# One adaptive-layernorm transformer layer on one core: routed results in rows of their own, diagonal maxima in pieces of their own, a projection in float16 halves, and weight splitting on GpSimd

## The chip, the cores and the metric

The kernel runs on one core of a Trainium2 chip. The metric is the device time of one execution in microseconds (us). Five engines work side by side, each through its own list of instructions in order: PE (matrix products, with its weight loads shown as PEld), DVE, ACT, POOL (GpSimd) and SP, which here only issues transfers. They meet through semaphores, and the order of each list is fixed in the program.

## The reference, cut to what matters

`x` has 8 batches of 1024 tokens with 256 features, all in float32. Per batch:

```
h = layernorm(x) * (1 + ca) + sa
q, k, v = h @ w_qkv                          (16 heads of 16 features)
x = x + ga * (softmax(causal(q k / 16)) v @ w_o)
h = layernorm(x) * (1 + cb) + sb
shared = (silu(h @ w1.T) * (h @ w2.T)) @ w3.T      (1024 hidden)
gates = sigmoid(h @ router.T), kept for the best 2 of 8 experts
routed = sum over the 2 of gate * expert(h)        (256 hidden each)
out = x + gb * (shared + routed)
```

The softmax needs the largest causal score of each row first, which is subtracted.

## The kernel before, in words

**Stages.** Work on attention and on the shared feed-forward part is woven together, batch by batch: while batch b runs attention, batch b-1 runs its projection with `w_o`, its second layernorm, its routing and its shared part. Five written-out orders in `ORDER_OF` say in which order the steps go: "first" (b = 0), "second" (b = 1), "loop" (b = 2 to 6), "last" (b = 7) and "end". Every engine walks the same list and takes the steps that concern it, so an engine's own order follows from this text, and `BANK_OF` says which of the 8 PSUM banks each step takes. A step waits for the one that had its bank before (`was_read`).

**Maxima** (steps `max:g:p`, `shifts:g`). A batch has 4 groups of heads, each with 2 pairs, and each pair needs all causal scores once for their row maxima. These are cut into 9 chunks of two 512-wide halves (`MAX_CHUNKS`): `max_rows` (L1763) writes a chunk with PE into two PSUM banks, `maxima` has DVE read it. Four of the nine are reduced by one `tensor_reduce` (L1265). The other five hold blocks on the diagonal, where the mask has to be added before the maximum: each piece of each half takes one `tensor_tensor_reduce` with the mask (L1271), 16 for a pair, each of which the trace shows as a custom instruction and a read of its accumulator. `shifts` (L1281 to L1284) joins the maxima of a row.

**Scores and values** (`scores:t`, `values:u`). 80 units a batch. PE computes a unit's scores (L1787), ACT their exponentials (L1081) into a ring of `RING` = 8 buffers, POOL zeroes what lies above the diagonal in the 32 diagonal units (L895, `select`), and PE multiplies with `v` (L1809). An exponential waits for the values of the unit 8 before it. ACT copies a finished sum (L1071), PE turns it (L1817), DVE normalises it into `o_tok` (L1292, L1294).

**Projection** (`ot`, `op`, `rest`). PE turns all of `o_tok` in float32 (`ot`, L1725 with `o_tok`), ACT copies the two halves to `feat` (L1155), and PE multiplies with `w_o` in float32 (L1895). Other products (q, k, v, router, shared and expert weights) already work on float16 high and low halves, three products for one; the v product is L1749.

**Weights** (`share:n`, in "first" only). 12 units of weights (4 shared, 8 experts) are loaded one after another into two buffers; ACT writes the high half scaled by 64 (L1092), DVE the low half (L1590), and the experts' halves go back to memory.

**Routing.** Each token's row (its two float16 halves, scores and own number) is written by an indirect transfer of POOL to the list of each of its two experts (L940). In "end" 71 tiles of 256 listed rows are worked off: SP loads the rows turned (L704) and their scores and numbers (L706), PE, ACT, DVE and POOL compute (L1848, L1133, L1478, L1140, L1483, L1859, L1490), and `add_tile` (L958) adds the result to the tokens' rows in memory by two indirect transfers with addition. Two sums, `sum0` and `sum1`, take turns, so a tile waits for the transfers of the tile two before it. `sum0` begins with the shared result (`store`), the rest with zeros that SP writes in "first" (`zero`, 11 transfers from L785 on). The final output of each half batch is (sum0 + sum1) * gb (`make_out`, L1498 and L1500); the last batch takes its shared part from `norm` (`own`, L1507, L1517, L1519).

## Time and profile before

| | us |
|---|---|
| median of the 3 runs (1962.32 to 1963.7) | 1962.77 |
| the profiled execution | 1956.23 |
| its span, first to last instruction | 1954.3 |
| PE busy | 1791.2 |
| DVE busy | 1584.1 |
| ACT busy | 992.4 |
| POOL busy | 821.8 |

The profiled execution took 1.9 us outside its span, and lies 6.5 us (0.33%) under the median. Busy times of an engine leave overlaps of its own instructions out; the sum over groups of rows does not. The granted clock is given as a share of 2.4 GHz.

### The profile page before, as it was taken

The numbers are of one execution on the slowest core, as the hardware profiler recorded it, in microseconds if no ns is written. First come the engines' busy times: TensorE is split into PE (matmuls) and PEld (weight loads), VectorE is DVE, ScalarE is ACT, GpSimd is POOL, SyncE is SP. The second block draws the span as 40 slices with busy tenths as digits, with TensorE's granted clock in tenths as the row PEclk, the third lists the DMA queues.
The fourth block names the chain that finished last, engine by engine and source line by source line (L and its number), as shares of the span: only waits on it lengthen the run. The fifth ranks groups of instructions, "written<-read, shape, count | busy, mean of one in ns | idle before, by whom it ended". The sixth has DMA issues, their size and how long they took to land. (4 is left out here: it accounts for less than half of the span.)

```text
span 1954.3 us, 46385 instructions
## 1 busy us (share of the span) xinstructions
PE 1791.2 (92%) x17118; PEld 1029.8 (53%) x17118; DVE 1584.1 (81%) x4431; ACT 992.4 (51%) x1330; POOL 821.8 (42%) x825
## 2 busy tenths in 40 slices
PE   5688889999999999999999999999999999899986
PEld 2233435445555454545454555455545777778664
DVE  7999979888988898788778888988997386665665
ACT  1467565655656565556555655566565433223321
POOL 1012144234324442444243433443244288877654
PEclk8688999999999999999999999999999999999998
DMA  4244521202121312121112121221113589999897
GB/s 140 87 164 139 219 71 38 83 10 76 40 55 47 89 32 53 48 88 36 60 36 83 34 62 39 83 50 51 29 51 121 144 123 147 150 167 132 184 276 226
DMA packets 219450, 183.99 MB, mean 94 GB/s; under 512 B 142544, under 2 KB 190168, under 8 KB 218080
## 3 DMA queue, kind: packets, MB, share of 16 engines
q1 hardware_dynamic: 192448, 144.77, 28.9%
q0 software_dynamic: 26592, 36.00, 9.9%
q8 instruction: 143, 2.34, 0.5%
q14 instruction: 75, 0.61, 0.1%
q10 hardware_dynamic: 192, 0.26, 0.1%
HBM read 57.82 MB, written 70.44 MB: 66 GB/s over the span
## 5 line engine op out<-in xcount | busy, mean ns | idle before, releaser
L1081 ACT ACTIVATE arena<-pair 128x1024 f32<-128x1024 f32 (+1 forms) x640 | 574.0, 939 | 265.6 <-PE pair L1787 263.3
L1271 DVE CUSTOM_DVE_ANT_0 pair<-pair,mask 128x512 f32<-128x512 f32 (+3 forms) x1024 | 472.3, 520 | 51.3 <-PE pair L1763 49.7
L1824 PE MATMUL pair<-feat_parts,ffn_sb 128*128 128x512 f16 x1536 | 382.3, 385 | 9.6 <-DMA feat_parts<-rows 9.3
L895 POOL TENSOR_SCALAR_AFFINE_SELECT arena<-arena 128x512 f32<-128x512 f32 x256 | 164.0, 656 | 510.7 <-ACT arena L1081 510.3
L1265 DVE TENSOR_REDUCE max_part<-pair 128x2 f32<-128x1024 f32 x256 | 312.4, 1220 | 23.3 <-PE pair L1763 22.0
L1809 PE MATMUL pair<-arena,v_sb 128*32 128x256 f32 (+1 forms) x5120 | 316.8, 372 | 11.0 <-POOL arena L895 7.8
L958 POOL DMA_INDIRECT sum<-arena,feat x142 | 231.4, 1630 | 79.6 <-issue 37.4
L1763 PE MATMUL pair<-arena 48*128 48x512 f16 (+3 forms) x1536 | 210.7, 342 | 40.4 <-DVE max_part L1271 11.5
L1787 PE MATMUL pair<-arena 50*128 50x256 f16 (+1 forms) x2560 | 215.5, 268 | 21.2 <-ACT arena L1081 6.4
L964 POOL TENSOR_TENSOR hidden<-silu_h,hidden 128x512 f16<-128x512 f32 x128 | 151.9, 1200 | 188.3 <-ACT hidden L1114 188.0
L1824 PEld LDWEIGHTS pair<-feat_parts,ffn_sb 128*128 128x128 f16 x1536 | 133.9, 98 | 180.0 <-issue 38.3
L1809 PEld LDWEIGHTS pair<-arena,v_sb 128*32 128x32 f32 x5120 | 142.4, 112 | 139.5 <-issue 60.8
L1848 PE MATMUL pair<-parts,arena 128*128 128x256 f16 x1704 | 202.1, 276 | 13.6 <-DVE arena L1490 8.8
L1848 PEld LDWEIGHTS pair<-parts,arena 128*128 x1704 | 165.8, 99 | 44.2 <-issue 19.0
L1868 PE MATMUL pair<-ffn_sb,hidden 128*128 128x256 f16 x1536 | 182.9, 273 | 1.4 <-POOL hidden L964 1.3
L1787 PEld LDWEIGHTS pair<-arena 50*128 50x128 f16 x2560 | 89.9, 95 | 158.5 <-issue 52.5
L1868 PEld LDWEIGHTS pair<-ffn_sb,hidden 128*128 128x128 f16 x1536 | 144.0, 98 | 37.0 <-issue 15.5
L940 POOL DMA_INDIRECT lists<-rows,slot_now x128 | 127.2, 994 | 58.9 <-issue 32.1
L1763 PEld LDWEIGHTS pair<-arena 48*128 48x128 f16 x1536 | 63.3, 95 | 166.5 <-ACT arena L1081 46.4
L1271 DVE DVE_READ_ACCUMULATOR2_ANT max_part<- 128x1 f32 x1024 | 144.8, 141 | 0.0
L1103 ACT ACTIVATE silu_h<-pair 128x512 f32<-128x512 f32 x112 | 66.8, 596 | 114.1 <-PE pair L1824 108.6
L1133 ACT ACTIVATE arena<-pair 128x512 f32<-128x512 f32 x71 | 42.2, 595 | 141.9 <-PE pair L1848 141.2
(204 smaller groups left out, 2134.4 us busy)
## 6 DMA issues: line engine op xcount, KB each, us to landing
arena<-parts SPq DMA_DIRECT2D x380, 64.0 KB, 2.3
sum<-feat_parts SPq DMA_DIRECT2D x9, 1024.0 KB, 7.2
rows<-x SPq DMA_DIRECT2D x8, 1024.0 KB, 5.6
x_sb<-x SPq DMA_DIRECT2D x16, 512.0 KB, 5.4
sum<-norm SPq DMA_DIRECT2D x14, 512.0 KB, 3.2
ffn_parts<-hidden SPq DMA_DIRECT2D x8, 768.0 KB, 4.3
arena<-ffn_parts SPq DMA_DIRECT2D x8, 768.0 KB, 6.2
x_sb<-ffn_w SPq DMA_DIRECT2D x6, 768.0 KB, 5.8
```

Source lines behind the costliest of these rows:

```text
L895: gp.affine_select(p, p, [[0, GH], [1, P]], ALU.is_ge, 0.0, 0, -1).then_inc(masked, 1)
L958: gp.indirect_dma_start(sum_dram[i % 2], bass.IndirectOffsetOnAxis(ap=tile_id[i % 8][:, t:t + 1], axis=0), tile_out[i % 4][:, t, :], None, ...
L964: gp.tensor_tensor(hidden[:, 1, k % 8, :], silu_h[:, k % 2, :], hidden[:, 0, k % 8, :], ALU.subtract).then_inc(hidden_low, 1)
L1081: sc.activation(to[:, :, lo:QC], of[:, :, lo:QC], ACT.Exp, scale=SCALE / QK_SCALE ** 2).then_inc(exp_done, 1)
L1265: vec.tensor_reduce(max_part[:, :, i, col:col + 1].rearrange("p s n -> p (s n)"), of, AX.X, ALU.max).then_inc(max_read, 1)
L1271: last = vec.tensor_tensor_reduce(scored, scored, mask[:, 512 - nk:], scale=1.0, scalar=NEG, op0=ALU.add, op1=ALU.max, accum_out=max_part[ ...
L1763: last = mm(to[:, 512 * s + at:512 * s + at + nk], q_stack[r, g, i, qt * P:(qt + 1) * P], k_stack[r, g, i, k0:k0 + nk], start=True, stop=True)
L1787: last = mm(to[:, at + lo:at + QC], k_stack[r, g, i, kt * P:(kt + 1) * P], q_stack[r, g, i, QC * c + lo:QC * (c + 1)], start=True, stop=True)
L1809: last = mm(to[32 * j:32 * j + 32, lo:QC], v_sb[:, kt, h:h + 32], probs[:, u % RING, at + lo:at + QC], start=(kt == 0), stop=(kt == 2 * c ...
L1824: last = mm(to[:, 0:512], w_up[s][W_PART[i]][:, f, m * RH + h * P:m * RH + (h + 1) * P], feat_parts[:, A_PART[i], f, c * 512:(c + 1) * 512 ...
L1848: last = mm(to[:, 512 * h + ROWS * m:512 * h + ROWS * (m + 1)], weights(W_PART[x] * UW + f * 2 * RH + m * RH + h * P, P), tile_feat[i % 4] ...
L1868: last = mm(to[:, 0:D], hidden[:, A_PART[i], j, t * P:(t + 1) * P], w_down[j // 2][W_PART[i]][:, j % 2, :], start=(i == 0 and j == 0), sto ...
```

## The change

Four things change, and with them all five written-out orders, the bank lists, the groups' places in the chunks, and some addresses.

1. **Diagonal maxima.** `MAX_CHUNKS` is cut anew: the 8 diagonal blocks of a pair fill two chunks (numbers 1 and 5, `DIAG_AT`) as 128-wide pieces, the other seven hold none. A chunk without them is reduced by one `tensor_reduce` that writes one maximum for each of its sub-blocks; `KEPT` = 5 places a row. A diagonal chunk is copied by ACT from PSUM to one of three buffers (`copy_max`), masked there by POOL (`select_max`) and reduced by DVE (`diag_max`). The buffers come out of the ring, which falls from 8 to 5.
2. **Projection.** `o_tok` is split into float16 halves by ACT and POOL, two tiles at a time (step `osp:c`, four a batch), turned by SP's transposing transfers (`turn_o`, two a step), and multiplied with float16 halves of `w_o` (48 products a batch).
3. **Weights.** POOL scales a loaded unit in place and later makes its low half; ACT still makes the high one; DVE has no part in it.
4. **Routed results.** Each token has two rows in `slots`, one for each choice; a tile's result is written there without addition (row number 2 * token, plus 1 where the tile's expert is the token's first choice). The shared part goes to `base`. No zeros are written. POOL now waits for the transfers of the tile just before. An output is (slot0 + slot1 + base) * gb.

```
-RING = 8
+RING = 5
+ARENA = 8
 MAX_CHUNKS = (
-    (((3, 0, 512, 0),), 24),
-    (((7, 0, 512, 0),), 28),
-    (((7, 512, 512, 0),), 29),
-    (((5, 0, 512, 0),), 14),
-    (((0, 0, 128, 0), (2, 0, 384, 128)), 3),
-    (((6, 0, 512, 0),), 16),
-    (((1, 0, 256, 0), (5, 512, 256, 256)), 10),
-    (((4, 0, 512, 0),), 21),
-    (((6, 512, 384, 0), (4, 512, 128, 384)), 17),
+    (((7, 0, 512, 0),), 0, 1, 512),
+    (((7, 896, 128, 0), (5, 640, 128, 128), (6, 768, 128, 256), (4, 512, 128, 384)), 1, 10, 128),
+    (((6, 0, 512, 0),), 20, 1, 512),
+    (((7, 512, 384, 0), (1, 0, 128, 384)), 2, 1, 128),
+    (((5, 0, 512, 0),), 10, 1, 512),
+    (((1, 128, 128, 0), (3, 384, 128, 128), (2, 256, 128, 256), (0, 0, 128, 384)), 9, 10, 128),
+    (((4, 0, 512, 0),), 30, 1, 512),
+    (((6, 512, 256, 0), (2, 0, 256, 256)), 22, 3, 256),
+    (((5, 512, 128, 0), (3, 0, 384, 128)), 14, 1, 128),
 )
+DIAG_AT = (1, 5)
...
+            def select_max(b, g, p):
+                n = at_diag(b, g, p)
+                pool.wait_ge(diag_copied, n)
+                some = copy_of(n).rearrange("p (q n) -> p q n", n=P)
+                gp.affine_select(some, some, [[0, 2 * 4], [-1, P]], ALU.is_ge, NEG, 0, 1).then_inc(diag_masked, 1)
...
+            def copy_max(b, v, g, p):
+                n = at_diag(b, g, p)
+                if past(n - COPIES):
+                    act.wait_ge(diag_read, n - COPIES)
+                act.wait_ge(max_full, at_max(b, g, p))
+                sc.activation(copy_of(n), buffer_of(v, ("max", g, p))[:, 0:1024], ACT.Copy).then_inc(diag_copied, 1)
...
+            def diag_max(b, g, p):
+                n = at_diag(b, g, p)
+                dve.wait_ge(diag_masked, n)
+                kept(g, p, copy_of(n).rearrange("p (s q n) -> p s q n", s=2, n=P)[:, :, :, 0:P]).then_inc(diag_read, 1)
...
+            def turn_o(f, c):
+                sp.wait_ge(o_low, f * O_SPLIT + c + 1)
+                sp.wait_ge(feat1_low, at_half(min(f + 1, B - 1), 1))
+                if past(f):
+                    sp.wait_ge(op_full, at_half(f - 1, 1))
+                for t in range(2 * c, 2 * c + 2):
+                    sp.dma_start_transpose(o_feat[:, :, :, t * P:(t + 1) * P].rearrange("p a f n -> p (a f) n"),
+                                           rows16[:, t, 0:2 * D]).then_inc(o_in[c // 2], 16)
...
+            def share_scaled(n):
+                pool.wait_ge(stage_in[n % 2], 16 * (n // 2 + 1))
+                gp.tensor_scalar(stage[n % 2], stage[n % 2], W_SCALE, None, ALU.mult).then_inc(w_scaled, 1)
+
+            def share_low(n):
+                pool.wait_ge(w_high, n + 1)
+                to = ffn_sb[:, n, :, :] if n < NS else expert_sb[n % 2]
+                gp.tensor_tensor(to[:, 1, :], stage[n % 2], to[:, 0, :], ALU.subtract).then_inc(w_low, 1)
...
             def add_tile(i):
 
-                pool.wait_ge(part_done, 16 * 2 * B)
-                pool.wait_ge(zeroed, ZEROED)
                 pool.wait_ge(y_ready, at_tile(i))
-                if i >= 2:
-                    sums_of(pool, i - 2)
+                if i >= 1:
+                    sums_of(pool, i - 1)
                 for t in range(RT):
-                    gp.indirect_dma_start(sum_dram[i % 2], bass.IndirectOffsetOnAxis(ap=tile_id[i % 8][:, t:t + 1], axis=0),
-                                          tile_out[i % 4][:, t, :], None, compute_op=ALU.add).then_inc(added[i % 2], 16)
+                    gp.indirect_dma_start(slot_dram, bass.IndirectOffsetOnAxis(ap=tile_id[i % 8][:, t:t + 1], axis=0),
+                                          tile_out[i % 4][:, t, :], None).then_inc(added[i % 4], 16)
```

## Rows read from the trace of the kernel before

**Rows 1.** The page, busy time of each engine over the whole span.
```profile
PE 1791.2 (92%) x17118; PEld 1029.8 (53%) x17118; DVE 1584.1 (81%) x4431; ACT 992.4 (51%) x1330; POOL 821.8 (42%) x825
```

**Rows 2.** Busy time by stretch of the span; the second line names the columns.
```profile
core 0: us, PE busy (x) PEld busy (x) DVE busy (x) ACT busy (x) POOL busy (x), PEclk, DMA share, GB/s
60.00:243.81 183.81, 153.38 (x1502) 67.80 (x1502) 169.99 (x467) 117.29 (x135) 29.84 (x42) 0.85 0.49 162
243.81:418.59 174.78, 160.68 (x1622) 78.00 (x1619) 148.64 (x437) 104.35 (x139) 69.54 (x78) 0.98 0.21 56
607.87:1369.80 761.93, 731.09 (x7289) 388.99 (x7288) 656.57 (x1940) 442.87 (x587) 292.81 (x326) 0.99 0.20 55
```

**Rows 3.** DVE alone, same stretches: first L1271, then L1265, then L1590.
```profile
60.00:243.81 183.81, 74.08 (x310) 0.85 0.49 162
607.87:1369.80 761.93, 245.03 (x1026) 0.99 0.20 55
...
60.00:243.81 183.81, 46.38 (x38) 0.85 0.49 162
607.87:1369.80 761.93, 156.97 (x129) 0.99 0.20 55
...
60.00:243.81 183.81, 20.97 (x12) 0.85 0.49 162
```

**Rows 4.** DVE groups of whole span: count, busy us, mean ns of one, idle before.
```profile
L1265 DVE TENSOR_REDUCE max_part<-pair 128x2 f32<-128x1024 f32 x256 | 312.4, 1220 | 23.3 <-PE pair L1763 22.0
L1453 DVE TENSOR_REDUCE feat<-v_sb 128x30 f32<-128x480 f32 x1 | 0.7, 653 | 0.0
```

**Rows 5.** PE groups from 607.87 to 1369.8 us, four batches of "loop".
```profile
L1895 PE MATMUL pair<-wo_sb,feat 128*128 128x256 f32 x128 | 29.8, 386 | 0.0
L1749 PE MATMUL pair<-wv_sb,feat 128*128 128x256 f16 x192 | 21.6, 273 | 0.0
L1725 PE MATMUL pair<-ident,o_tok 128*128 128x128 f32 x77 | 11.8, 306 | 0.0
```

**Rows 6.** PE in order of time: start, us, what, count; two maxima chunks, then one.
```profile
804.51 0.39 PE L1763 MATMUL pair<-arena 48*128 48x512 f16 x2
...
82.95 0.39 PE L1763 MATMUL pair<-arena 48*128 48x128 f16 x4 [0.41 <-DVE max_part L1265]
```

**Rows 7.** ACT and POOL groups of the whole span, nearest to the new instructions.
```profile
L1155 ACT ACTIVATE feat<-pair 128x1024 f32<-128x1024 f32 x16 | 16.2, 1024 | 20.1 <-PE pair L1725 20.1
L1114 ACT ACTIVATE hidden<-silu_h 128x512 f16<-128x512 f32 x128 | 78.2, 629 | 16.3 <-DVE silu_h L1312 16.2
L895 POOL TENSOR_SCALAR_AFFINE_SELECT arena<-arena 128x512 f32<-128x512 f32 x256 | 164.0, 656 | 510.7 <-ACT arena L1081 510.3
L964 POOL TENSOR_TENSOR hidden<-silu_h,hidden 128x512 f16<-128x512 f32 x128 | 151.9, 1200 | 188.3 <-ACT hidden L1114 188.0
```

**Rows 8.** Waits from 607.87 to 1369.8 us: total us, times, longest.
```profile
PEld pair L1787 <- DVE max_part L1271: 10.7, 30, 0.4
...
PEld pair L1809 <- POOL arena L895: 7.4, 6, 2.0
```

**Rows 9.** POOL's indirect transfers: both groups, then the first and last start of L958.
```profile
L958 POOL DMA_INDIRECT sum<-arena,feat x142 | 231.4, 1630 | 79.6 <-issue 37.4 <-DVE arena L1490 30.4 <-DMA sum<-arena,feat 11.6
L940 POOL DMA_INDIRECT lists<-rows,slot_now x128 | 127.2, 994 | 58.9 <-issue 32.1 <-DVE slot_now L1398 26.2 <-DMA sum<-arena,feat 0.3
...
L958 POOL DMA_INDIRECT sum<-arena,feat x142: 1539/1547/2587, 1561.6 to 1931.0; - x142
```

**Rows 10.** POOL in order of time: a tile's second transfer, the first two tiles later.
```profile
1875.41 1.54 POOL L958 DMA_INDIRECT sum<-arena,feat  x1 [0.30 <-issue]
...
1884.28 2.56 POOL L958 DMA_INDIRECT sum<-arena,feat  x1 [3.63 <-DMA sum<-arena,feat]
```

**Rows 11.** One stretch in order of time, DVE and POOL side by side.
```profile
1903.35 1.98 DVE L1483 TENSOR_TENSOR arena<-arena 128x512 f16<-128x512 f32 x1 [0.16 <-ACT arena L1140]
...
1903.04 1.73 POOL L964 TENSOR_TENSOR hidden<-silu_h,hidden 128x512 f16<-128x512 f32 x1
```

More of the change, by code:

```diff
@@ L374, in adaln_layer @@
     gb_dram = nc.dram_tensor("gb", [1, B * D], F32).ap()
-    sum_dram = [nc.dram_tensor(f"sum{p}", [B * T + ROWS, D], F32).ap() for p in range(2)]
+    base_dram = nc.dram_tensor("base", [B * T, D], F32).ap()
+    slot_dram = nc.dram_tensor("slots", [TOPK * (B * T + ROWS), D], F32).ap()
     list_dram = nc.dram_tensor("lists", [LIST_ROWS, RW // 2], F32).ap()
@@ L613, in sums_of @@
         def sums_of(engine, i):
-            engine.wait_ge(added[i % 2], (i // 2 + 1) * ADDED)
+            engine.wait_ge(added[i % 4], (i // 4 + 1) * ADDED)
         ADDED = 16 * RT
@@ L667, in turn_rows @@
                 sp.wait_ge(row_low, at_half(f, h))
-                if v == "second" and h == 0:
-                    sp.wait_ge(zeroed, ZEROED)
                 if past(f):
@@ L1011, in _ @@
             norm1_inverse(0)
[L1013 to L1014 removed]
+            gp.tensor_copy(row_at[:, :, :], ids[:, :, :]).then_inc(placed, 1)
+            pool.wait_ge(placed, 1)
+            split_wo()
+            for p in range(MAXES):
+                if OF_DIAG[p]:
+                    select_max(0, 0, p)
             batch(0, "first")
@@ L1174, in batch @@
                         part_hi(b if at[0] >= EARLY else b + 1, v, at[0])
-                    elif kind == "share":
+                    elif kind == "share" and at[0] < UNITS_OF_W:
                         share(at[0])
@@ L1186, in _ @@
             part_hi(0, "start", 1)
+            for p in range(MAXES):
+                if OF_DIAG[p]:
+                    copy_max(0, "start", 0, p)
             shift_copy(0, "start", 0)
@@ L1361, in route @@
                 t = slice(4 * h, 4 * h + 4)
-                some, top = choice[:, t, :], peak[:, t]
+                some = choice[:, t, :]
                 def wide(a):
@@ L1647, in _ @@
             for p in range(MAXES):
-                maxima(0, "start", 0, p)
+                if not OF_DIAG[p]:
+                    maxima(0, "start", 0, p)
+                elif p > DIAG_AT[0]:
+                    diag_max(0, 0, max(q for q in range(p) if OF_DIAG[q]))
+            diag_max(0, 0, max(p for p in range(MAXES) if OF_DIAG[p]))
             shifts(0, 0, 0)
```

648 lines of the change are left out of this document (346 added, 302 removed).

## The prediction

> **What bounds the kernel now.** I read the page first, then busy time by stretch, then the groups of single engines, then waits and order of time. Over the whole span PE is busy 92%, DVE 81% [rows 1]; that mean hides three regimes. In the stretch 60 to 243.81 us ("first") DVE is busy 170.0 of 183.8 us, 92%, and PE only 153.4, at a granted clock of 0.85, which mixes the levels 1.2 and 2.4 GHz after PE had waited; here DVE sets the pace [rows 2]. In the four batches from 607.87 to 1369.8 us ("loop", 190.5 us each) PE is busy 731.1 of 761.9 us, 96%, DVE 86%, ACT 58%, POOL 38%: PE sets the pace and DVE is a close second [rows 2]. In "end" 71 tiles follow each other at a mean of 5.28 us: the first and the last of their 142 indirect transfers start 369.4 us apart, and 369.4/70 = 5.28 [rows 9].
>
> **The maxima.** DVE spends 245.0 us on the masked pieces and 157.0 us on plain reductions in four loop batches, 100.5 us a batch, overlaps left out [rows 3]. After it there are 72 reductions a batch. A plain one moves as many elements as now, 1.22 us [rows 4]. The 16 of a batch that read a masked copy have no row of their size: scaled from the 480-element one, 0.653 us, they would take 1.39 us; nothing in the trace excludes that a buffer is read faster than PSUM, and 0.61 us, half the plain one, is my lower bound. I take 1.22 us, the row with the same size [rows 4]. So 72 x 1.22 = 87.8 us, 12.7 us a batch less on DVE (10 to 22).
> PE writes the same columns in 36 matmuls for a pair of heads instead of 24. A chunk of four matmuls took 0.39 us, just as one of two [rows 6]. So the lower bound is nothing; the upper is 96 more matmuls a batch at that chunk's 0.1 us each, 9.6 us. I take 1 us a batch, nearest to the rows of equal chunks.
> ACT gets 16 copies of 1024 at 1.02 us, 16.4 us a batch; POOL 16 masks of 1024, twice the 0.656 us of a 512 one, 21.0 us [rows 7]. ACT then stands at 110.7 + 16.4 = 127 us of 190 a batch, POOL at 73.2 + 21.0 = 94. Both stay under PE, and PE's bank is free as soon as ACT has copied. What they can cost is lateness: an exponential queued behind a copy that waits for its buffer, a diagonal unit's zeroing behind a mask that waits for its copy. PE's weight loads waited for the zeroing 7.4 us in all four batches [rows 8]; tripled, that is 15 us more, 4 us a batch, the upper bound; nothing is the lower.
> The ring of 5 costs at most when an exponential waits for the values five units before. A unit takes 190.5/80 = 2.4 us, so it has 12 us; exponential, zeroing and product need about 2.5. I cost it at nothing; its cover goes where POOL is blocked some 9 us, as by eight indirect list transfers in a row, 8 x 0.994 [rows 9].
>
> **The projection**, once for each of the 8 batches. Removed from PE: 29.8/4 = 7.45 us of float32 products and 16 turns at 11.8/77 = 0.153 us, 2.45 us; added: 48 float16 products at 21.6/192 = 0.1125 us, 5.4 us [rows 5]. Net 4.5 us less on PE. The bounds are 3.5 and 5, since busy times of neighbours overlap. ACT loses two copies of 1.02 us and gets four of 512 at 0.63; POOL gets four subtractions at 1.2 us [rows 7]; both are beside PE. SP issues 8 more transposing transfers a batch and waits for the low halves ahead of each two; behind them in its list stand the next q and k transfers. PE has other listed work meanwhile, so I cost it at nothing; uncovered, some 3 us a batch.
>
> **The weights**, in "first" only. DVE loses 21.0 us [rows 3]. POOL gets 12 scalings of 1536, three times the 512-wide mask's 0.656, 1.97 us, and 12 subtractions at three times 1.2, 3.6 us: 67 us [rows 7] on top of 29.8 and 21 of 183.8, or 64%. ACT's part is the same. A zeroing may queue 5.6 us behind a pair of these, within the ring's 12.
>
> **The routed results.** The 11 zero transfers of "first" go; they are on no engine's path. An issue falls from 1.63 us to, by the list transfers, 0.994 us [rows 9], 90 us less on POOL for 142, mostly hidden. But a tile now waits for the transfers of the tile just before. Their landing has no row without addition. With addition and late in the run, a tile's second transfer, issued until 1876.95 us, was waited for until 1884.28, 7.3 us [rows 10]; 71 tiles at 5.28 us mostly went without such a wait, as 11.6 us in all show [rows 9]. Two issues with their 0.3 us gap [rows 10] are 2.3 us; so at 5.28 us a tile there is room for a landing of 3.0 us. I take that it fits, cost 0, with a bound of 10 us less and 70 us more. Outputs need a third addition and a third 512 KB load each half batch; DVE has 1.2 us for it, and the last loads are listed behind more shared work than now. Cost 1.5 us.
>
> **The sum**, against the profiled 1956.2 us. "First": DVE, the pace, loses 12.7 + 21.0 = 33.7 us; ACT at 134 and PE at 153, part of it at the lower clock, are next, so I take two thirds, 22 us. "Second", five "loop" and "last": PE loses 4.5 and gains 1; a DVE lighter by 12.7 us ends some of the waits of PE's loads for maxima, of which one row alone is 10.7 us in four batches [rows 8], worth 2; lateness of ACT and POOL costs 0.5. That is 5 us each, 35 us for seven. "End": 4.5 for its projection against 1.5, 3 us. In all 60 us, giving 1896. The median lies 6.5 us above the profiled run, so I predict 1903.
>
> **Two rules against the trace.** Beside a POOL subtraction of 1.73 us instead of its mean of 1.20, a DVE operation on two buffers in SBUF took 1.98 us [rows 7, 11]. The Trainium skill (Perfetto Trace Analysis, Optimizing Scalar/DVE Operations) says that GpSimd and DVE share a read port, so that moving work between them may not help. The trace agrees for that pair; the reductions that read PSUM are the bulk of what stays, so I charge nothing in the loop. By the rule alone, the 67 us moved in "first" would come back as DVE waits and the 22 us would shrink to about 8, 1917 in all.
>
> PE's weight loads are busy 389.0 of 761.9 us, 51%, though its products show 96% [rows 2]. The Trainium skill (Perfetto Trace Analysis, Identifying the Most-Contended Engine) says that matmul busy time is no good measure of PE's headroom and that the weight loads' share is. By it PE would have room and DVE's relief would be worth more; that is rival C.
>
> **The rivals.**
> A, slower: **the tail bound by its own results.** If a plain row transfer lands in 4.0 us, a tile's chain on POOL is 2.3 + 4.0 = 6.3 us, 1.0 us over 5.28, and 71 tiles cost 72 us: 1903 + 72 = 1975. It decides from a landing of 3.0 us; at 3.8 it eats the whole gain. For it: the 7.3 us seen. Against: hardly any waiting for landings in all, and POOL's shorter issue. 10%.
> B, **the loop gives nothing**: PE is paced by more, smaller pieces, POOL's masks and the short ring, and the projection's saving is eaten. Then "first" and "end" alone count: 1963 - 25 = 1938. For it: PE's idle time is 31 us in four batches, so little is to be had. Against: the projection's work truly goes. 22%.
> C, **DVE's relief is worth more**: PE's busy time holds stalls, and the loop falls by 10 us a batch; with 33 for "first" and 10 for "end", 1963 - 113 = 1850. For it: the weight loads' 51%. 18%.
> D, **the new orders cancel it** everywhere and nothing moves: 1962. 5%.
>
> **The numbers.** My forecast, 1903, has 45%. The range is 1855 to 1950: it holds the forecast with its bounds, B, and C for the better part, and leaves out A, D and C's far half, some 20%. Faster by over 0.2% (4 us, about what a measurement can tell here): forecast, B and C, 85%. Within 0.2%: 5%, D. Slower: A, 10%.
>
> **What would show it.** Right: "first" near 162 us with DVE near 136 us busy; a loop batch near 185.5 us, DVE near 151 us, POOL near 99; 48 short products a batch for `w_o`; POOL's transfers at about 1.0 us each. Wrong: POOL waiting for landings between tiles at 6 us or more (A); loop batches of 190 us with PE waiting for zeroing or exponentials (B); loop batches under 182 us (C).

## The result: slower by 3%, and the profile after

The changed kernel takes 2020.98 us (median of 8 runs, 2015.58 to 2027.49) beside 1962.64 us of the kernel before on the same chip: a ratio of 1.0294, 95% interval 1.0269 to 1.0318, some 58 us lost where 60 were to be won. The profiled execution took 2019.22 us; its span is 2017.5, 63.2 us more than that of before.

The page of the changed kernel, busy time of each engine and the groups that are new (columns as in [rows 1, 4]):

```profile
PE 1799.9 (89%) x17886; PEld 1014.4 (50%) x17886; DVE 1517.9 (75%) x2705; ACT 1110.0 (55%) x1474; POOL 1003.5 (50%) x1026
...
L1361 DVE TENSOR_REDUCE max_part<-pair 128x2 f32<-128x1024 f32 (+2 forms) x448 | 535.4, 1219 | 99.5 <-PE pair L1857 96.6
...
L940 POOL TENSOR_SCALAR_AFFINE_SELECT arena<-arena 128x1024 f32<-128x1024 f32 x128 | 140.5, 1097 | 112.3 <-ACT arena L1144 112.2
...
L1144 ACT ACTIVATE arena<-pair 128x1024 f32<-128x1024 f32 x128 | 131.3, 1026 | 55.4 <-PE pair L1857 51.8
L1361 DVE TENSOR_REDUCE max_part<-arena 128x8 f32<-128x1024 f32 x128 | 155.0, 1211 | 7.2 <-POOL arena L940 7.1
```

Nearly every unit price was met: 1.22 and 1.21 us for the two reductions, 1.03 for a copy, 1.10 for a mask (1.31 was charged), 0.96 for an issue at the median. DVE fell from 81% to 75%. Most of the work was priced rightly; the time was not.

The stretches of [rows 2] are cut at a step of POOL, its move of the last heads' v rows. In the new orders this step stands elsewhere: in "second" ahead of the first products with `w_o` and in "last" behind them, each the other way round than before. A stretch that begins or ends there holds different work in the two kernels. So "first" is shown for comparison with runs of the same order alone:

```profile
60.00:241.80 181.80, 148.83 (x1552) 64.72 (x1556) 129.53 (x176) 131.54 (x153) 130.17 (x85) 0.82 0.37 112
```

A fairer mark is PE's first product for v (L1749 before, L1843 after), the v mark. In "loop" both orders list the same counts of scores, values, maxima and shared products ahead of it. From the first batch of "loop" to the fifth, before and then after (columns as in [rows 2]):

```profile
576.80:1338.90 762.10, 729.56 (x7274) 387.78 (x7273) 655.61 (x1938) 441.52 (x584) 292.80 (x324) 0.99 0.20 55
...
578.50:1329.90 751.40, 721.56 (x7658) 372.11 (x7657) 626.52 (x1073) 500.27 (x656) 387.08 (x412) 0.99 0.23 61
```

Four loop batches take 751.4 us where they took 762.1: 10.7 us less, with 8.0 us less of PE's busy time and 29.1 us less of DVE's. In four runs below that leave this loop as it is they take 749.9 to 755.2 us, and in two that leave the loop of before as it is 759.3 and 759.9, so most of the gain is real. In "first" the same mark, with one chunk of maxima more ahead of it, comes 7.6 us later than before:

```profile
196.18 2.58 PE L1749 MATMUL pair<-wv_sb,feat 128*128 128x256 f16 x22
...
203.78 2.47 PE L1843 MATMUL pair<-wv_sb,feat 128*128 128x256 f16 x19
```

The clean mark for the whole of attention is the first routed transfer.

The routed transfers of the changed kernel (L1026): the whole run, then the middle of the stage, then its end, where the output loads run beside them:

```profile
L1026 POOL DMA_INDIRECT slots<-arena,feat x142: 954/960/1961, 1558.1 to 1979.2; - x142
its engine sat idle before it (us, times) until:
  DVE arena L1590: 104.2, 30
  DMA slots<-arena,feat: 103.1, 32
...
DMA to landing us min/median/max: 2.4/3.2/8.5
...
DVE arena L1590 <- DMA slots<-arena,feat: 67.2, 24, 8.4
...
L1026 POOL DMA_INDIRECT slots<-arena,feat x63: 954/958/1366, 1682.7 to 1849.8; - x63
...
DMA to landing us min/median/max: 2.4/2.8/4.5
...
L1026 POOL DMA_INDIRECT slots<-arena,feat x36: 954/961/1961, 1849.8 to 1979.2; - x36
...
DMA to landing us min/median/max: 2.4/5.5/8.5
```

With [rows 9] this splits the 63.2 us. Up to the first routed transfer the change is 3.5 us ahead (1558.1 against 1561.6). From the first to the last it takes 421.1 us against 369.4, 51.7 more. From there to the end of the span it takes 38.3 against 23.3, 15.0 more. So attention as a whole gave almost nothing: the 7.6 us lost in "first" are made good in "second" and the loop, and some 5.5 us of the loop's gain are lost again in "last" (9.0 us ahead at the mark of 1329.9, 3.5 at the first transfer). The routed stage and the end lost the rest. POOL waits 103.1 us for landings where it waited 11.6 [rows 9], and DVE, which must not overwrite a result that is still being sent, 67.2 us where it waited 18.4.

What the waits cost shows on PE. The stage from the first transfer to the last, before and then after:

```profile
1561.60:1931.00 369.40, 337.67 (x2816) 270.25 (x2815) 243.40 (x554) 105.67 (x175) 278.15 (x185) 0.99 0.97 173
...
1558.10:1979.20 421.10, 347.90 (x2822) 274.42 (x2820) 253.23 (x579) 103.04 (x171) 187.20 (x186) 0.94 0.66 167
```

Before, PE was busy 91% of this stage, so POOL's shorter issues had little to give there, though its busy time fell by 91 us. After, PE is idle 73.2 us instead of 31.7, and nearly as many products take 10.2 us more, at a granted clock that fell from 0.99 to 0.94 (a mix of the levels 1.2 and 2.4 GHz, after PE had waited). Together these are the 51.7 us.

How one tile's chain looks, POOL of the changed kernel in order of time:

```profile
1750.48 0.96 POOL L1026 DMA_INDIRECT slots<-arena,feat  x1 [3.29 <-DMA slots<-arena,feat]
1751.74 0.96 POOL L1026 DMA_INDIRECT slots<-arena,feat  x1 [0.31 <-issue]
1756.45 0.96 POOL L1026 DMA_INDIRECT slots<-arena,feat  x1 [3.76 <-DMA slots<-arena,feat]
```

Two issues and a wait of 3.76 us make 5.97 us a tile. In the kernel before the same part of the run went at 4.1 us a tile, with 62 transfers from 1679.1 to 1804.2 us:

```profile
L958 POOL DMA_INDIRECT sum<-arena,feat x62: 1539/1543/2005, 1679.1 to 1804.2; - x62
```

Once the wait is late, it reaches PE through POOL's list. The longest stall, the changed kernel in order of time, POOL, then ACT, then PE:

```profile
1898.02 0.95 POOL L1026 DMA_INDIRECT slots<-arena,feat  x1 [6.46 <-DMA slots<-arena,feat]
...
1905.22 0.96 POOL L1026 DMA_INDIRECT slots<-arena,feat  x1 [4.99 <-DMA slots<-arena,feat]
...
1907.47 1.16 POOL L1032 TENSOR_TENSOR hidden<-silu_h,hidden 128x512 f16<-128x512 f32 x1
...
1908.66 0.60 ACT L1189 ACTIVATE silu_h<-pair 128x512 f32<-128x512 f32 x1 [23.78 <-POOL hidden L1032]
...
1909.40 1.89 PE L1942 MATMUL pair<-parts,arena 128*128 128x256 f16 x8 [19.67 <-ACT silu_h L1189]
```

The low half of a shared unit (L1032) stands in POOL's list behind tiles that wait 6.5 and 5.0 us for landings. ACT waits 23.78 us for it, and PE 19.67 us for ACT.

### The profile page after: what moved, and what is told of

It is laid out like the page before. It is cut to its first block and busy times, and to the rows that moved or that the text cites. A ratio compares the mean times of both kernels' runs of the same rounds, so it can differ in the third digit from the quotient of the medians.

```text
span 2017.5 us, 46837 instructions
## 1 busy us (share of the span) xinstructions
PE 1799.9 (89%) x17886; PEld 1014.4 (50%) x17886; DVE 1517.9 (75%) x2705; ACT 1110.0 (55%) x1474; POOL 1003.5 (50%) x1026
## 5 line engine op out<-in xcount | busy, mean ns | idle before, releaser
L1361 DVE TENSOR_REDUCE max_part<-pair 128x2 f32<-128x1024 f32 (+2 forms) x448 | 535.4, 1219 | 99.5 <-PE pair L1857 96.6
L1903 PE MATMUL pair<-arena,v_sb 128*32 128x256 f32 (+1 forms) x5120 | 338.8, 377 | 5.4 <-POOL arena L934 3.0
L1026 POOL DMA_INDIRECT slots<-arena,feat x142 | 144.5, 1018 | 237.6 <-DVE arena L1590 104.2
L1857 PE MATMUL pair<-arena 48*128 48x128 f16 (+3 forms) x2304 | 212.8, 284 | 42.6 <-DVE max_part L1361 13.4
L1942 PE MATMUL pair<-parts,arena 128*128 128x256 f16 x1704 | 210.6, 284 | 41.4 <-ACT silu_h L1189 19.7
L1032 POOL TENSOR_TENSOR hidden<-silu_h,hidden 128x512 f16<-128x512 f32 x128 | 148.3, 1161 | 150.8 <-ACT hidden L1202 150.3
L1903 PEld LDWEIGHTS pair<-arena,v_sb 128*32 128x32 f32 x5120 | 130.3, 111 | 140.4 <-issue 78.2
L940 POOL TENSOR_SCALAR_AFFINE_SELECT arena<-arena 128x1024 f32<-128x1024 f32 x128 | 140.5, 1097 | 112.3 <-ACT arena L1144 112.2
L1857 PEld LDWEIGHTS pair<-arena 48*128 48x128 f16 x2304 | 82.6, 97 | 173.8 <-issue 55.1
L1962 PEld LDWEIGHTS pair<-ffn_sb,hidden 128*128 128x128 f16 x1536 | 145.4, 98 | 38.5 <-issue 14.1
L1144 ACT ACTIVATE arena<-pair 128x1024 f32<-128x1024 f32 x128 | 131.3, 1026 | 55.4 <-PE pair L1857 51.8
L1361 DVE TENSOR_REDUCE max_part<-arena 128x8 f32<-128x1024 f32 x128 | 155.0, 1211 | 7.2 <-POOL arena L940 7.1
```

The lines of the kernel that those rows point to most:

```text
L940: gp.affine_select(some, some, [[0, 2 * 4], [-1, P]], ALU.is_ge, NEG, 0, 1).then_inc(diag_masked, 1)
L1026: gp.indirect_dma_start(slot_dram, bass.IndirectOffsetOnAxis(ap=tile_id[i % 8][:, t:t + 1], axis=0), tile_out[i % 4][:, t, :], None).then_ ...
L1032: gp.tensor_tensor(hidden[:, 1, k % 8, :], silu_h[:, k % 2, :], hidden[:, 0, k % 8, :], ALU.subtract).then_inc(hidden_low, 1)
L1361: return vec.tensor_reduce(to, of, AX.X, ALU.max)
L1857: last = mm(to[:, 512 * s + at:512 * s + at + nk], q_stack[r, g, i, qt * P:(qt + 1) * P], k_stack[r, g, i, k0:k0 + nk], start=True, stop=True)
L1903: last = mm(to[32 * j:32 * j + 32, lo:QC], v_sb[:, kt, h:h + 32], probs[:, u % RING, at + lo:at + QC], start=(kt == 0), stop=(kt == 2 * c ...
```

## The experiments

Medians are given with the ratio to the kernel before, measured on the same chip, and its 95% interval. Runs that edit the changed kernel are to be held against its 1.0294.

**The wait for the tile before.** The first run takes it away by giving the tiles other tensors, the second puts it into the kernel before, and the third asks how much slack is needed.

```
-                if i >= 1:
-                    sums_of(pool, i - 1)
+                if i >= 4:
+                    sums_of(pool, i - 4)
...
-                    gp.indirect_dma_start(slot_dram, ...
+                    gp.indirect_dma_start(slots_of[i % 4], ...
...
-                sp.dma_start(both[c], of[:, half_rows(m), :, :]).then_inc(sums_in[c], 16)
+                of = x[m % B].rearrange("(p t k) d -> p t k d", p=P, k=TOPK)
+                sp.dma_start(both[c], of).then_inc(sums_in[c], 16)
```

> The changed kernel with four result tensors instead of one: tile i writes tensor i mod 4 and waits for tile i-4 instead of i-1. The output stage loads rows of x, in the same shapes and sizes, in place of the routed results (the sum therefore leaves the routed part out). Theory 1 (the wait of each tile for the landing of the tile before sets the routed stage, 2.2 us for the two issues and 2.5 to 6 us of landing): the 142 routed transfers take 365 to 385 us from first to last as in the kernel before (369) instead of 421, and the whole run 1960 to 1980 us. Theory 2 (the extra loads of the base and the longer output work set the routed stage, the wait only follows): at most 15 us come back, 2005 us or more.

Measured: 1964.31 us, 1.0010 (0.9982 to 1.0037). The routed transfers of this run:

```profile
L1027 POOL DMA_INDIRECT slots<-arena,feat x142: 955/963/2000, 1556.8 to 1925.6; - x142
...
POOL slots L1027 <- DVE arena L1591: 125.3, 38, 11.2
```

368.8 us from first to last, and among POOL's waits none for a landing: theory 1. Loads of the same size, the base's and those of x in place of the results, and the longer output work are still in this kernel, so theory 2 falls. The run ends 54 us earlier than the changed kernel's span (1963.4 against 2017.5), and 37.8 us still follow the last routed transfer.

```
-                if i >= 2:
-                    sums_of(pool, i - 2)
+                if i >= 1:
+                    sums_of(pool, i - 1)
```

> The kernel before, with one thing changed: a tile waits for the landing of tile i-1 instead of i-2 before it issues its accumulating transfers; nothing else moves. Theory 1 (own landing): two issues of 1.63 us and the pauses around them, then a landing of 2.5 us or more, come to 6.2 us or more per tile against 5.2 on average before, so at least 60 us are lost, 2020 us or more. Theory 2: the wait fits in the room that the other engines leave, 1962 to 1975 us.

Measured: 2117.73 us, 1.0798 (1.0761 to 1.0834), some 155 us lost by this one line: theory 1.

```profile
L958 POOL DMA_INDIRECT sum<-arena,feat x142: 1540/1546/2438, 1562.8 to 2089.5; - x142
...
POOL sum L958 <- DMA sum<-arena,feat: 192.6, 57, 8.7
...
DMA to landing us min/median/max: 3.6/3.9/8.8
```

The transfers take 526.7 us, 157.3 more than before and 7.5 a tile. A transfer with addition lands in 3.9 us at the median, a plain one of the change in 3.2. With the same wait the change's transfers lose 51.7 us instead of 157.3, so its shorter issue and landing seem to have helped, but they could not pay for the wait.

Whether the change needs this wait at all was not tried. Each of a token's two rows is written by one tile alone, so the tokens' rows do not ask for it; no run takes the wait away with a single tensor.

The first edit with two tensors (`slots_of[i % 2]`) and this wait:

```
-                if i >= 1:
-                    sums_of(pool, i - 1)
+                if i >= 2:
+                    sums_of(pool, i - 2)
```

> As the run with four result tensors (outputs add rows of x in place of the routed results, so the routed part is left out of them), but with two tensors and a wait for tile i-2. If one tile of slack is all that was missing: 1960 to 1972 us, no worse than four tensors by more than 6 us. If the landings of 5 us and more under the output loads need more than one tile of slack: the first 55 tiles as with four tensors, the last 16 slower, 1975 to 1990 us.

Measured: 1964.73 us, 1.0021 (0.9998 to 1.0044), transfers from 1556.5 to 1925.4 us, 5.4 us of waits for landings in all: the first of the two cases. One tile of slack is enough, even under the output loads.

The shared piece of the stall moved forward, on POOL alone (`hid_first` is a new helper that sorts POOL's own list):

```
-                for kind, *at in WORK[v]:
+                for kind, *at in hid_first(WORK[v]) if v == "end" else WORK[v]:
...
+        while x[0] == "hid" and m > n - 3 and own[m - 1][0] == "ty":
+            m -= 1
```

> The changed kernel with one thing moved: in the last stage GpSimd makes the low half of a shared unit's hidden rows ahead of up to two tiles' transfers that stood before it in its order. Theory 1a (the stall of 20 us at 1889 us, and smaller ones, come from this piece standing in GpSimd's order behind tiles that wait for landings): 15 to 25 us are won, 1996 to 2006 us. Theory 1b (the chain of landings goes on through the stall, so the tiles end no earlier): at most 6 us won, 2014 to 2022 us.

Measured: 2039.87 us, 1.0365 (1.0317 to 1.0413): no gain, a miss of both theories. That it is slower than the change is not shown: the intervals touch, the four runs spread from 2020.86 to 2045.67, and in the profile 14 of the 26 us more lie ahead of the first routed transfer (1572.2 against 1558.1), where the program is the changed kernel's own. POOL waits less for landings, and more for DVE, and it now stands in front of the shared pieces:

```profile
POOL slots L1036 <- DVE arena L1600: 124.0, 33, 8.3
POOL slots L1036 <- DMA slots<-arena,feat: 80.0, 28, 7.1
...
POOL hidden L1042 <- ACT hidden L1212: 18.8, 8, 6.1
```

So the stall looks like a symptom: turning entries of the list round did not mend a list with one wait too many.

**The projection alone.** The kernel before, its `ot` steps replaced by four `osp` steps (as in the change), first placed right after `raw:-1` and where `ot:0` stood, then both groups where `ot:0` and `ot:1` stood.

```
-                            for i in range(NF):
-                                last = mm(to[...], feat[:, i, ...], wo_sb[:, i, :], ...
+                            for x in range(len(W_PART)):
+                                for i in range(NF):
+                                    last = mm(to[...], o_feat[:, A_PART[x], i, ...], wo_sb[:, W_PART[x], i, :], ...
```

> The kernel before with only the output projection in float16 halves (no transposes of the attention's output on TensorE, 8 matmuls of half the time per row tile), everything else as before. Theory A (TensorE at 96% in the loop is the bound, as the prediction had it): 4.5 us in each of seven stages and the end, 1925 to 1935 us. Theory B (what TensorE gives back is eaten by waits for the scores' and maxima's readers): 1950 to 1965 us. Theory C (the freed time is real here, and in the change it was the smaller maxima matmuls and their waits that ate it): nearer 1930 than 1955.

Measured: 2009.78 us, 1.0245 (1.0216 to 1.0273), slower, and outside all three ranges. One row of ACT's waits in its four loop batches tells why:

```profile
ACT rows L1176 <- DMA lists<-rows,slot_now: 29.8, 4, 7.5
```

The split writes into the rows that the list transfers of the batch before still read, so ACT, and behind it everything, stands 7.5 us in each batch. It tells nothing of the projection, so it was placed later:

> The kernel before with only the projection in float16 halves, as in the earlier run of this kind, but with the four pieces of the split placed where the kernel before had its two groups of transposes, so some 10 us later, when the rows they share a buffer with have been listed. The earlier placement held ScalarE for 7.5 us in each batch (its wait for the listed rows), and TensorE for 8.5 us. If that placement was all that was wrong with it: 7 to 9 us come back in each of seven stages and the 4.5 us show, 1925 to 1945 us. If the freed time is eaten by other waits: 1950 to 1965 us. If the split itself (ScalarE, GpSimd and the transposes on the queue) is what costs: 1975 us or more.

Measured: 1974.12 us, 1.0065 (1.0042 to 1.0088), between the second and the third range. The stall is gone (36 us came back), but no gain shows: the loop batches take 190 to 192 us, as before, and POOL's first mark comes 5 us later. From v mark to v mark four batches take 763.2 us (before 762.1), though PE is busy 718.0 us in them instead of 729.6. Here 11.5 us less of PE were worth nothing. That the split's own work on ACT, POOL and SP ate them is not excluded by this run; the halved projection below has no such work.

**Where "first" went.** The weights' scale and low halves back to ACT and DVE in the changed kernel, and alone onto POOL in the kernel before:

```
-                act.wait_ge(w_scaled, n + 1)
+                act.wait_ge(stage_in[n % 2], 16 * (n // 2 + 1))
...
+                    elif kind == "share" and at[0] >= 1:
+                        n = at[0] - 1
+                        dve.wait_ge(w_high, n + 1)
+                        to = ffn_sb[:, n, :, :] if n < NS else expert_sb[n % 2]
+                        vec.scalar_tensor_tensor(to[:, 1, :], stage[n % 2], W_SCALE, to[:, 0, :], ALU.mult, ALU.subtract).then_inc(w_low, 1)
```

> The changed kernel with the scale of the weights back on ScalarE and their low halves back on VectorE, at the places of the order where the change has them on GpSimd. Theory P (in the first stage the masks wait behind the weights on GpSimd, so relieved VectorE gains nothing): the first stage gets shorter by 5 us or more, 2008 to 2016 us. Theory Q (the first stage is bound by the chain scores, exponentials and values at the lower clock, whoever makes the weights): within 4 us of the changed kernel, 2017 to 2025 us. Theory R (VectorE is again the bound): longer by 10 us or more.

Measured: 2012.61 us, 1.0261 (1.0227 to 1.0295). The interval overlaps that of the change; in the profile the first stretch, cut in the same order, is 8.4 us shorter (173.4 against 181.8), the size that theory P wanted. But more than the masks waited: in that stretch of the change DVE waits 6.6 us for masks, and ACT 12.0 us for POOL's scalings ahead of the high halves. This run has neither wait.

```
+                    elif kind == "share":
+                        share_scaled(at[0])
+                        share_low(at[0])
...
-                    elif kind == "share":
-                        n = at[0]
-                        dve.wait_ge(w_high, n + 1)
```

> The kernel before with the scale and the low halves of the weights on GpSimd, at the places of its own order, and nothing else. It takes 21 us from VectorE in the first stage, where VectorE was 92% busy, and gives GpSimd 67 us by the estimate. Theory A (VectorE paces that stage, the prediction's term): the first stage 10 to 20 us shorter, 1942 to 1952 us. Theory P (the masks of the exponentials queue behind 5.6 us pieces on GpSimd and the gain is lost): 1958 to 1968 us. Theory S (buffers shared by GpSimd and VectorE slow VectorE's other work as well): over 1970 us.

Measured: 1997.63 us, 1.0188 (1.0157 to 1.0219), some 37 us lost. POOL's groups in its first 300 us:

```profile
L934 POOL TENSOR_SCALAR x_sb<-x_sb 128x1536 f32<-128x1536 f32 x6 | 24.5, 4091 | 0.2
...
L939 POOL TENSOR_TENSOR hidden<-norm,hidden 128x1536 f16<-128x1536 f32 x4 | 12.4, 3102 | 6.4 <-ACT hidden L1104 6.4
```

A scaling takes 4.09 us where 1.97 was charged; the low half 3.10, where 3.6 was. In this run POOL also stands still for ACT's high half between the two, which the change avoids by making the low half one step later, so the 37 us are not the change's own cost. The time is in theory S's range, but not for its reason: ACT waits 38.5 us for the scalings, while the same DVE operations are only some 6 us longer in all. Both runs agree on the sign: here GpSimd was the wrong place for this work.

The ring alone, in the changed kernel:

```
-RING = 5
+RING = 6
...
-COPIES = 3
+COPIES = 2
```

> The changed kernel with six buffers of exponentials instead of five and two copies of diagonal blocks instead of three (the room is shared). If the ring of five costs in the loop: the exponentials wait less and each batch is shorter by 1 us or more, 2004 to 2014 us. If not: within 4 us of the changed kernel, 2017 to 2025 us. If the third copy was what kept the maxima from waiting: slower, 2025 to 2040 us.

Measured: 2026.37 us, 1.0325 (1.0294 to 1.0356), not to be told from the change, though it lies at the edge of the third case. A sixth buffer, paid for with the third copy, gained nothing that shows; the two were not separated.

**What the loop responds to.** Four edits of the kernel before and two pairs of them. First the maxima without their mask:

```
-                for _, _, nk, at in pieces:
-                    for s in range(2):
-                        scored, to = of[:, s, at:at + nk], col + at // P
-                        last = vec.tensor_tensor_reduce(scored, scored, mask[:, 512 - nk:], ...
+                nk = 512 if len(pieces) == 1 else P
+                to = max_part[:, :, i, col:col + 512 // nk]
+                vec.tensor_reduce(to, of.rearrange("p s (q n) -> p s q n", n=nk), AX.X, ALU.max).then_inc(max_read, 1)
```

> The kernel before with the maxima taken over the whole chunk, the masked triangle of the diagonal blocks with it (any bound above the row's scores may be subtracted ahead of the exponentials): 72 plain reductions of 1.22 us a batch on VectorE and no masked pieces. That is the change's relief of VectorE, 12 us a batch, without its copies on ScalarE, its masks on GpSimd, its smaller matmuls and its shorter ring. Theory A (VectorE paces the first stage and ends some of TensorE's waits in the loop, as predicted): 10 us of the first stage and 2 of each other batch, 1934 to 1942 us. Theory B (the loop is held by TensorE, relief of VectorE is worth nothing there): only the first stage, 1948 to 1956 us. Theory C (VectorE's relief is worth most): 6 us or more in every batch, under 1920 us.

Measured: 1950.39 us, 0.9946 (0.9926 to 0.9966), 11 us faster than the kernel before. "First", "second" and four loop batches, in the order of the kernel before and so to be held against [rows 2]:

```profile
60.00:236.90 176.90, 148.00 (x1500) 65.34 (x1498) 155.05 (x202) 117.19 (x135) 29.75 (x42) 0.87 0.50 168
236.90:405.50 168.60, 158.66 (x1622) 77.06 (x1619) 137.61 (x243) 103.88 (x139) 69.61 (x78) 0.99 0.22 58
598.30:1358.70 760.40, 730.40 (x7293) 389.00 (x7292) 618.64 (x1074) 443.33 (x587) 292.66 (x325) 0.99 0.20 55
```

The first two stretches are 6.9 and 6.2 us shorter. The loop lost 38 us of DVE's busy time and 1.5 us of its own: theory B for the loop, though "second" gained too.

> The kernel before with one of the two products of each output projection left out (the output lacks that half): TensorE has 16 float32 matmuls of 0.23 us less in each batch, 3.6 us, nothing else moves. Theory A (at 96% TensorE's work is the time): 3.6 us in each of seven batches and the end, 1930 to 1938 us. Theory B (other engines fill the gap, TensorE merely waits longer for the maxima's and scores' readers): 1952 to 1962 us.

> The two last edits together: maxima without the mask and half of the projection left out. If the two engines take turns as the bound, so that neither relief alone is worth its size: more than the sum of the two single gains by 10 us or more. If each counts by itself: the sum of the two within 5 us.

> The kernel before with both products of each projection made twice (the second pair overwrites the first, the output is the same): TensorE has 32 float32 matmuls more in each batch, 7.2 us. If TensorE's work is the time from there on: 7 us in each of seven batches and the end, 2010 to 2020 us. If the gaps take up part of it, as they kept part of what was taken away: 1970 to 2000 us.

```
-                            for i in range(NF):
+                            for i in range(1):
```

In the doubled projection that line is `for i in (0, 1, 0, 1):`. Measured: half the projection 1957.63 us, 0.9989 (0.9968 to 1.0011), no difference; both reliefs 1940.51, 0.9906 (0.9879 to 0.9934); projection twice 2014.97, 1.0270 (1.0247 to 1.0294). Four loop batches of the halved and of the doubled projection:

```profile
609.10:1366.00 756.90, 717.49 (x7225) 374.47 (x7224) 656.40 (x1940) 443.30 (x587) 289.11 (x325) 0.99 0.20 55
```

```profile
624.40:1413.10 788.70, 759.42 (x7417) 414.11 (x7416) 656.62 (x1940) 442.85 (x587) 292.48 (x325) 0.99 0.19 53
```

PE's busy time of 731.09 us fell by 13.6 and the time by 5.0; it rose by 28.3 and the time rose by 26.8. Work added to PE is paid almost in full (the first theory of that run). Of work taken away about a third returned here, and too little in the whole run to measure (theory B). The two reliefs together gained 21 us, their sum is 14: between the two cases of that run, and with these intervals no proof that they help each other. Their four loop batches take 754.1 us, 7.8 less than before, not far from the change's 10.7.

```
-                    if kind == "scores" and is_diag(at[0]):
-                        select(b, at[0])
...
-                if is_diag(u % SLOTS):
-                    pe.wait_ge(masked, b * DIAGS + masks_to(u))
-                else:
-                    pe.wait_ge(exp_done, at_unit(b, u))
+                pe.wait_ge(exp_done, at_unit(b, u))
```

> The kernel before without GpSimd's zeroing of the future half of the diagonal exponentials (that masking is left out of the output); the value products of the 32 diagonal units of a batch wait for the exponentials alone. Theory L (the loop is held by the chain from scores over exponentials and zeroing to value products, so that work taken from TensorE or VectorE returns only in part): each batch 2 us or more shorter, 1930 to 1948 us. Theory E (TensorE's own work sets the loop and the half projection was only too small to see): 1955 to 1965 us.

> Both: no zeroing of the diagonal exponentials, and one of the two products of the projection left out (both are missing from the output). Theory L: the 3.6 us a batch that the half projection alone did not return come back once the chain is shorter, 20 us or more below the run without zeroing alone. Theory E: the same small difference as between the half projection and the kernel before, at most 8 us.

Measured: 1951.58 us, 0.9954 (0.9938 to 0.9970), and 1945.44 us, 0.9912 (0.9892 to 0.9932). Without the zeroing, four loop batches took 750.5 us, 11.4 less, so the chain from exponentials to value products does hold part of the loop; the whole run, 8 us faster, lies between the ranges of both theories. The halved projection on top gained only some 6 us more, where theory L wanted 20: theory E's range, though the first run had spoken against E.

## Why the prediction was wrong

It forecast 1903 us with 45% and gave slower by the routed stage's own results, rival A, 10%. Rival A's mechanism is what happened, and beside it attention gave next to nothing, as in rival B.

1. **"I take that it fits, cost 0"** (the routed results) is the step that failed first. The room of 3.0 us was worked out from 5.28 us a tile, a mean over 71 tiles in which PE sometimes worked on other things. Where tiles follow each other closely the rows give 4.1 us, so the room was 4.1 - 2.3 = 1.8 us against a landing of 2.8 us, and late in the run 5.5. Removing the wait brought back the transfers' 369 us; adding it to the kernel before made them 157 us longer. The stage's 51.7 us lie inside the bound "70 us more". Rival A had the mechanism, but its "3.0 us" from which it decides was wrong: in mid-stage landings took 2.8 us, less than that, and tiles still waited. That its 72 us come near the measured 51.7 is luck, for they rest on a landing of 4.0 us throughout and on the mean of 5.28. Its 1975 was also laid on a forecast whose other gains did not come.
2. **"That is 5 us each, 35 us for seven"** was mis-sized. A loop batch gave 2.7 us (10.7 in four), and between the mark in "first" and the first routed transfer all seven stages together gave some 11 us (1365.4 to 1354.3). PE did lose the work it was to lose: in the four batches 192 short products in 22.4 us, in place of 29.8 us of long ones [rows 5] and 10.2 us of turns, 4.4 us a batch where 4.5 was forecast. The smaller maxima matmuls cost 2.2 us more in four batches (103.6 against 101.4), not 4. What the sum left out is above all the value products, 2560 as before, but busy for 163.3 us in place of 153.3: one takes as long as before, but they overlap less. So PE was relieved by 2.0 us a batch and not by 3.5. Why they overlap less was not tested. The rows of the change, then the value products of before:

```profile
L1857 PE MATMUL pair<-arena 48*128 48x128 f16 (+3 forms) x1152 | 103.6, 275 | 13.9 <-DVE silu_h L1401 5.8 <-DMA arena<-parts 4.0 <-ACT arena L1169 2.1
L1903 PE MATMUL pair<-arena,v_sb 128*32 128x256 f32 (+1 forms) x2560 | 163.3, 366 | 2.1 <-POOL arena L934 1.9
L1990 PE MATMUL pair<-wo_sb,feat 128*128 128x256 f16 x192 | 22.4, 273 | 0.0
...
L1809 PE MATMUL pair<-arena,v_sb 128*32 128x256 f32 (+1 forms) x2560 | 153.3, 363 | 7.0 <-POOL arena L895 6.6
```

   Reading 96% as "PE sets the pace" was right for added work and too simple for removed work: the other chains are only just covered. The projection alone, half a projection, and 38 us less of DVE each left the loop within 5 us in four batches; projection and DVE together gave 7.8 and 10.7. Rival B, a loop that gives nothing, is refuted for the loop batches, although attention as a whole came out near it. Which of the close chains takes over in which place stays open.
3. **"First": two thirds of 33.7 us.** Instead of 22 us less, the stage took 7.6 us more by the v mark. DVE's relief was real where nothing came with it: the maxima without their mask gave 6.9 us there and 6.2 in "second". The weights' part was mis-sized: a scaling of 1536 elements costs POOL 4.09 us instead of 1.97, 86 us in all instead of 67 (12 x 4.09 + 12 x 3.10). The sum also had no wait of ACT's high half for the scaling, which came to 12.0 us. With the weights off POOL 8.4 us of the stage come back. What took the rest (copies, masks, order or ring) was not separated.
4. **"End", 3 us.** 15.0 us were lost behind the last transfer. The trace of the changed kernel there, PE and then DVE in order of time:

```profile
1986.69 11.97 PE L1962 MATMUL pair<-ffn_sb,hidden 128*128 128x256 f16 x96 [2.83 <-POOL hidden L1032]
...
1999.04 1.22 DVE L1598 TENSOR_TENSOR feat<-feat 128x1024 f32<-128x1024 f32 x1
2000.35 1.23 DVE L1606 TENSOR_TENSOR feat<-feat 128x1024 f32<-128x1024 f32 x1
2001.61 1.22 DVE L1608 TENSOR_TENSOR feat<-feat,wo_sb 128x1024 f32<-128x1024 f32 x1
```

```profile
1928.88 10.64 PE L1868 MATMUL pair<-ffn_sb,hidden 128*128 128x256 f16 x96 [1.34 <-POOL hidden L964]
```

   The second fence is the same step of the kernel before. The last shared products end 19.5 us after the last transfer starts (1998.7 against 1979.2). Before, they ended 8.5 us after it (1928.88 + 10.64 against 1931.0). That is 11 us, and it goes with the new order: behind the last tile (`ty:70`) it lists 23 steps of `up` and four of `hid`, the old one none, and with four tensors, too, 37.8 us followed. The other 4 us are the outputs: twelve operations of 1.22 us behind the last product in place of nine, 3.7 us where 1.5 was charged for the stage.
5. **Right** were the unit prices but POOL's scaling and the mechanism of rival A; nothing spoke against the ring at no cost. The chances of what the range leaves out, A, D and half of C, add up to 24%, not "some 20%".

Two rules were weighed ahead of the result. The trace shows DVE and POOL in each other's way on SBUF. In the four loop batches one DVE operation took 630 ns at the mean in place of 479 (the change, then before):

```profile
L1325 DVE SCALAR_TENSOR_TENSOR norm<-x_sb,mean_var,gates_sb 128x256 f32<-128x256 f32 x32 | 18.8, 630 | 3.9 <-POOL rstd L946 3.7
...
L1229 DVE SCALAR_TENSOR_TENSOR norm<-x_sb,mean_var,gates_sb 128x256 f32<-128x256 f32 x32 | 14.0, 479 | 0.0
```

The mean mixes two cases. Of the 32, 24 took 0.47 to 0.49 us, as before. The other 8 began while a mask of POOL was running, took 0.85 or 1.31 us, and ended 0.28 us after it. Two of them in order of time, DVE and then POOL:

```profile
723.78 1.70 DVE L1325 SCALAR_TENSOR_TENSOR norm<-x_sb,mean_var,gates_sb 128x256 f32<-128x256 f32 x2
...
723.96 1.25 POOL L940 TENSOR_SCALAR_AFFINE_SELECT arena<-arena 128x1024 f32<-128x1024 f32 x1 [0.35 <-ACT arena L1144]
```

The first of the two begins ahead of the mask and takes 0.48 us, the second begins under it and takes 1.31. (L1316 does the same under POOL's subtractions, 513 ns at the mean in place of 408; the reductions that read PSUM did not change.) That agrees with the rule of the Trainium skill (Perfetto Trace Analysis, Optimizing Scalar/DVE Operations) that GpSimd and DVE share a read port. Such collisions are part of why DVE's busy time fell by 29.1 us in four batches, where 50.8 were forecast (4 x 12.7). As the loop hardly responded to DVE alone, no lost time is shown for them.

The rule of the Trainium skill (Perfetto Trace Analysis, Identifying the Most-Contended Engine) that the weight loads' share tells PE's headroom pointed to rival C. The doubled projection speaks against it: with weight loads at 51% [rows 2], added products were paid almost in full.

## What to carry to other kernels

Before a wait is moved one step nearer, work out the room from the stretch where the steps follow each other most closely, not from a mean over a stage, and count a transfer's landing as part of the queue that waits for it: one tile of slack was the difference between 1965 and 2021 us. An engine that is 96% busy charges for nearly every added instruction but may pay back only part of a removed one; before a relief is priced, take that work out (a halved product, a mask left away) and see whether the time moves. Cut two kernels at a step that has the same work ahead of it in both: cut at POOL's move of the v rows, four loop batches of the change come out at 762.5 us and hide that they took 751.4. If a bound will do in place of an exact value, dropping the masked form of an operation (maxima over the whole chunk) is worth trying first: it ran in 1950.39 us, against 1961.12 for the kernel before on the same chip. The change's way, its parts moved to other engines, was not run alone.

## What the runs showed of the hardware beyond that

- An indirect transfer of 128 rows landed in 2.8 us at the median in mid-stage and in 5.5 us at the end of the stage, where output loads of 512 and 1024 KB ran beside it (longest 8.5), 3.2 us over the whole stage; one with addition in 3.9 us over the whole stage (the kernel before with the wait).
- On GpSimd, scaling a 128x1536 float32 buffer in place by a constant took 4.09 us, and subtracting two such operands into float16 3.10 us: the operation with one operand was the dearer one.
- A read of 1024 float32 elements for a maximum took DVE 1.211 us from SBUF and 1.219 us from PSUM: the copy to SBUF bought no faster reduction.
- In the first stretch the granted clock mixes the levels 1.2 and 2.4 GHz. It stood at 0.82 in the changed kernel, with PE idle for 33.0 us of 181.8, and at 0.87 with the weights off GpSimd, idle for 32.2 of 173.4. In the order of before it stood at 0.85, idle for 30.4 of 183.8 [rows 2], and at 0.87 with the maxima without mask, idle for 28.9 of 176.9.
- Waits cost PE twice in the routed stage. Its products were busy 336.2 us at a granted clock of 0.97 with four tensors and 347.9 us at 0.94 in the change; in the kernel before 337.7 us at 0.99, and with the wait 367.6 us at 0.86.
- A DVE operation with operands in SBUF that began under a POOL operation ended only after it (0.85 to 1.31 us in place of 0.48); one that began first kept its time.
